# A mixture-of-experts stage: all sixteen experts on every token, or the two chosen ones on rows sorted through DRAM

**Trace summary.** One profiled execution on the slowest core, in us unless ns is written; L12 is line 12 of the kernel. 1 busy time (PEld: TensorE's weight loads), 2 busy tenths in 40 slices (PEclk: granted clock), 3 DMA queues, 4 the chain that ended last, 5 costly groups with the idle time before them and its releaser, 6 DMA issues.

```text
span 1003.1 us, 20181 instructions
## 1 busy us (share of the span) xinstructions
PE 896.2 (89%) x7553; PEld 814.7 (81%) x7553; DVE 639.7 (64%) x975; ACT 402.4 (40%) x690; POOL 519.8 (52%) x376
## 2 busy tenths in 40 slices
PE   5097775999999999999999998999999998988994
PEld 4096774899889998998799987999799877977993
DVE  7112547437965697559954895469855996587553
ACT  1001113245533553445434552355344544454552
POOL 2000212336854585458644864458545865686774
PEclk9597766999999999999999999999999998999997
DMA  5665151053004400351015200440000000000000
GB/s 83 69 83 61 21 59 20 9 58 33 2 10 54 52 2 11 35 57 16 10 19 59 31 2 12 52 55 2 10 1 2 10 10 1 8 3 9 2 10 18
DMA packets 43267, 26.60 MB, mean 27 GB/s; under 512 B 20106, under 2 KB 42906, under 8 KB 43162
## 3 DMA queue, kind: packets, MB, share of 16 engines
q1 hardware_dynamic: 43162, 25.16, 20.8%
HBM read 21.81 MB, written 3.34 MB: 25 GB/s over the span
## 4 chain that ended last, share of the span: by engine, by line
PE 64%; DVE 16%; issue 8%; SPq 5%; DMA 4%; POOL 2%; ACT 1%; DVEq 0%; POOLq 0%; ACTq 0%
PE expert_ps L704 26%; PE hidden_ps L688 13%; PE front L474 10%; DMA xt<-in_x 4%; SPq L355 4%; DVE shared L1106 4%; PE front L584 3%; PE front L630 3%; PE front L567 2%; DVE shared L981 2%; PE front L647 2%; PE front L617 1%; PE front L676 1%; PE front L605 1%; DVE shared L1052 1%
## 5 line engine op out<-in xcount | busy, mean ns | idle before, releaser
L704 PEld LDWEIGHTS expert_ps<-w2s,shared 128*102 128x102 f32 x4096 | 448.5, 171 | 62.0 <-DVE shared L1106 18.2
L1173 POOL TENSOR_TENSOR shared<-shared 102x512 f32<-102x512 f32 x224 | 324.6, 1449 | 255.5 <-DVE shared L1106 249.5
L704 PE MATMUL expert_ps<-w2s,shared 128*102 128x64 f32 x4096 | 439.0, 251 | 13.2 <-DVE shared L1106 13.0
L778 ACT ACTIVATE shared<-hidden_ps,b1s 128x408 f32<-128x408 f32 x512 | 304.9, 604 | 359.2 <-PE hidden_ps L688 357.6
L1106 DVE TENSOR_TENSOR shared<-expert_ps,shared 102x512 f32<-102x512 f32 x256 | 175.5, 686 | 204.7 <-PE expert_ps L704 185.2
L688 PE MATMUL hidden_ps<-x2T,w1s 128*128 128x408 f16 x1024 | 262.0, 339 | 10.2 <-ACT shared L778 8.0
L474 PE MATMUL front<-wemb,xt 96*112 96x128 f32 x448 | 97.4, 382 | 32.9 <-DMA xt<-in_x 32.9
L1153 POOL TENSOR_TENSOR st<-st,mhalf 102x16 f32<-102x16 f32 x24 | 69.8, 2909 | 101.4 <-DVE st L932 99.9
L474 PEld LDWEIGHTS front<-wemb,xt 96*112 96x112 f32 x448 | 95.0, 306 | 33.5 <-issue 29.2
L688 PEld LDWEIGHTS hidden_ps<-x2T,w1s 128*128 128x128 f16 x1024 | 97.6, 112 | 25.1 <-ACT shared L778 12.7
L1163 POOL TENSOR_TENSOR shared<-hL,ba_b 102x1024 f32<-102x1024 f32 x8 | 20.8, 2600 | 94.8 <-DVE hL L962 94.8
(11 more groups left out here) (188 smaller groups left out, 877.5 us busy)
## 6 DMA issues: line engine op xcount, KB each, us to landing
xt<-in_x SPq DMA_DIRECT2D x48, 196.0 KB
xt<-in_x SPq DMA_DIRECT2D x48, 192.5 KB
out<-shared SPq DMA_DIRECT2D x16, 204.0 KB
shared<-in_L_ffn_w SPq DMA_DIRECT2D x1, 512.0 KB, 5.8
w2s<-in_L_ffn_w SPq DMA_DIRECT2D x1, 512.0 KB, 5.8
shared<-const_iota SPq DMA_DIRECT2D x1, 392.0 KB, 3.1
shared<-const_pos SPq DMA_DIRECT2D x1, 392.0 KB
hL<-in_txt SPq DMA_DIRECT2D x16, 8.0 KB, 1.9
```

Source lines behind the costliest of these rows:

```text
L704: m = mm(O[0:TOK, u % 2, 128 * c + D * (n % 2):128 * c + D * (n % 2 + 1)], hid[:, n % 4, TOK * c:TOK * (c + 1)], w2s[:, n % EXPERTS, :], s ...
L778: act.activation(hid[:, n % 4, :], Z[:, n % 2, 0:GROUP], ACT.Relu, bias=b1s[:, n % EXPERTS:n % EXPERTS + 1]).then_inc(sems["hidden"], 1)
L1173: tt(a, a, tmp[:, (7 * g + ep) % TMPS], ALU.add).then_inc(sems["added"], 1)
```

**Starting point.**

| | before |
|---|---|
| time, median of 3 runs | 1011.41 us (1004.66 to 1014.78) |
| span of the profiled execution | 1003.1 us |
| mean granted TensorE clock | 0.942 |
| TensorE busy | 896.2 us, 89% |
| TensorE weight loads | 814.7 us, 81% |
| VectorE busy | 639.7 us, 64% |
| GpSimd busy | 519.8 us, 52% |
| ScalarE busy | 402.4 us, 40% |
| chain that ended last | PE 64%, DVE 16%, issue 8%, SPq 5%, DMA 4%, POOL 2% |
| HBM read, written | 21.81 MB, 3.34 MB |

**Reference program.**

```python
h = _L0_tok_ref(x, ...)                       # patch embedding, 3 graph layers, projection
h = jnp.concatenate([h, txt], axis=1)         # (16, 816, 64)
h = h + _L0_attn_ref(_layernorm(h), ...)
h = h + _L0_ffn_ref(_layernorm(h), ...)

def _L0_ffn_ref(x, gate_w, gate_b, w1, b1, w2, b2, gamma, beta):
    topk_vals, topk_idx = jax.lax.top_k(x @ gate_w + gate_b, 2)
    topk_w = jax.nn.softmax(topk_vals, axis=-1)
    h = jax.nn.relu(jnp.einsum('bsh,ehf->bsef', x, w1) + b1)      # e = 16, f = 128
    expert_out = jnp.einsum('bsef,efh->bseh', h, w2) + b2
    sel = jnp.take_along_axis(expert_out, topk_idx[:, :, :, None], axis=2)
    y = x + jnp.sum(topk_w[..., None] * sel, axis=2)
    return (y - mean(y)) / jnp.sqrt(var(y) + EPS) * gamma + beta
```

**Modification.** The experts work on the chosen tokens alone. Per pair there are 2 x 1632 rows (each token twice), sorted by expert and padded to blocks of 128 rows of one expert: at most 41 blocks.

- After the gating, TensorE ranks each token within its expert (17 small matmuls of the picks), and VectorE works out for each token and choice the row it gets (`where`), and for each block its expert.
- GpSimd scatters the tokens (two f16 parts, 256 bytes a row) into a DRAM buffer with 32 indirect transfers of 102 rows per pair. One transfer in two parts brings the sorted rows back, 128 partitions x 41 blocks; TensorE turns them.
- Per block: one hidden product (two parts, 128 columns) with the weights of the block's expert, addressed by a register; a ReLU; one output product. The outputs go to DRAM in 6 transfers, and GpSimd gathers them back, 32 indirect transfers of 102 rows per pair. VectorE weighs and adds the two.
- The tables are one now: a period has 128 slots, and a pair goes through graph, attention, experts and final work over some 480 slots, so that up to four pairs are under way. The program is unrolled, with no loop. x2, x2T, the gates and `yn` have one set now; `where`, the block owners, the gate values and `hres` three.

```diff
-TMPS = 3
-STEPS = 4 * EXPERTS
+CHUNKS = 2 * NC
+BLOCK = 128
+BLOCKS = (2 * 2 * SEQ + EXPERTS * (BLOCK - 1)) // BLOCK
+PER_BANK = 8
+BANKS = -(-BLOCKS // PER_BANK)
+HIDS = 4
+SETS = 3
+PERIOD = 128
...
+ATTENTION = (
+    ("ln_sum", "dve", 0, 128), ("ln_sub", "dve", 0, 128), ("ln_square", "act", 0, 132), ("ln_var", "dve", 0, 132),
+    ("hbeta", "pool", 0, 128), ("ln_rstd", "pool", 0, 132), ("ln_apply", "dve", 0, 138), ("x1_turn", "pe", 0, 142),
...
+    ("attn_bias", "dve", 0, 172), ("ln_square", "act", 1, 178), ("ln_var", "dve", 1, 178),
+    ("ln_rstd", "pool", 1, 178), ("res_gamma", "dve", 0, 180), ("ln_apply", "dve", 1, 186),
...
+    ("ln_var", "dve", 2, 198), ("ln_rstd", "pool", 2, 198), ("ln_apply", "dve", 2, 206), ("x2_hi", "dve", 0, 206),
...
+    ("top2_exp", "act", 0, 228), ("top2_c", "dve", 0, 228), ("ranks", "pe", 0, 230), ("places", "dve", 0, 232),
...
+EXPERT = tuple(("scatter", "pool", i, 240 + 2 * i) for i in range(2 * CHUNKS)) + (
+    ("sorted", "sp", 0, 304),
+) + tuple((what, where, g, 312 + 2 * g) for g in range(BANKS) for what, where in (("turn", "pe"), ("turned_copy", "act"))
+) + (("owner_ids", "pe", 0, 322),) + tuple(
+    (what, where, j, 324 + j) for j in range(BLOCKS + 2) for what, where in (("expert", "pe"), ("hidden_relu", "act"))
+) + tuple((what, where, g, 328 + PER_BANK * (g + 1)) for g in range(BANKS)
+          for what, where in (("y_copy", "act"), ("y_store", "sp")))
+
+FINAL = tuple(("gather", "pool", i, 384 + 2 * i) for i in range(2 * CHUNKS)) + tuple(
+    (what, where, b, slot + 32 * b) for b in range(2) for what, where, slot in (
+        ("combine", "dve", 420), ("f_sum", "dve", 424), ("f_sub", "dve", 426), ("f_square", "act", 430),
+        ("f_var", "dve", 432), ("f_rstd", "pool", 433), ("f_gamma", "dve", 434), ("f_apply", "dve", 438),
+        ("f_residual", "dve", 444), ("store", "sp", 446),
+    ))
...
+        def run(name, step, setup_step=None):
+
+            pairs, once = at(GRAPH + ATTENTION + EXPERT + FINAL, name), at(WEIGHTS, name)
+            for n in range(SLOTS):
+                for p in range(PAIRS):
+                    for what, idx in pairs.get(n - PERIOD * p, ()):
+                        step(what, idx, p)
+                for what, idx in once.get(n, ()):
+                    setup_step(what, idx)
...
+                elif what == "sorted":
+                    after(sp, "scattered", p, 16 * 2 * CHUNKS)
+                    after(sp, "xs_turned", p, 0)
+                    after(sp, "y_stored", p, 0)
+                    src = xs_d.rearrange("(p j) f -> p j f", j=BLOCKS)
+                    sp.dma_start(xs[:, 0:HEAD, :], src[:, 0:HEAD, :]).then_inc(sems["xs_a"], 16)
+                    sp.dma_start(xs[:, HEAD:, :], src[:, HEAD:, :]).then_inc(sems["xs_b"], 16)
...
                 elif what == "x1_turn":
                     after(pe, "normed", p, 1)
+                    after(pe, "base", p, 0)
...
+                elif what == "owner_ids":
+                    after(pe, "owners_ready", p, 2)
+                    for j0 in range(0, BLOCKS, 32):
+                        j1 = min(j0 + 32, BLOCKS)
+                        _, ids = nc.values_load_multi_w_load_instructions(
+                            owner_id[0:1, p % SETS, j0:j1], engines=(mybir.EngineType.PE,), min_val=0,
...
+            def hidden(p, j):
+
+                k = p * BLOCKS + j
+                after(pe, "xsT_ready", p, j // PER_BANK + 1)
+                after(pe, "hidden", p, j - 1)
                 for part in range(2):
+                    m = mm(Z[:, k % 2, 0:BLOCK], w1s[:, part, bass.ds(owners_now[j], 1), :].rearrange("p o f -> p (o f)"),
+                           xsT[:, j, :], start=(part == 0), stop=(part == 1))
                 m.then_inc(sems["hidden_ps"], 1)
...
+            def outputs(p, j):
...
+                mm(O[:, g % 2, D * q:D * (q + 1)], hid[:, k % HIDS, :],
+                   w2s[:, bass.ds(owners_now[j], 1), :].rearrange("p o d -> p (o d)"), start=True, stop=True
+                   ).then_inc(sems["outputs_ps"], 1)
...
+                elif what == "hidden_relu":
+                    if idx < BLOCKS:
+                        k = p * BLOCKS + idx
...
+                        act.activation(hid[:, k % HIDS, :], Z[:, k % 2, 0:BLOCK], ACT.Relu,
+                                       bias=b1b[:, p % SETS, idx:idx + 1]).then_inc(sems["hidden"], 1)
...
+                elif what == "combine":
+                    b = idx
+                    after(dve, f"gathered_{b}", p, 16 * CHUNKS)
+                    for k in range(2):
+                        tt(yg[:, k, b], yg[:, k, b], bc(gk[:, p % SETS, k, NC * b:NC * (b + 1)], D), ALU.mult
+                           ).then_inc(sems["weighed"], 1)
+                    after(dve, "weighed", p, 2 * b + 2)
+                    tt(ys[:], yg[:, 0, b], yg[:, 1, b], ALU.add).then_inc(sems["joined"], 1)
+                    after(dve, "joined", p, b + 1)
+                    tt(ys[:], ys[:], base[:, p % 2, b], ALU.add).then_inc(sems["summed"], 1)
...
-                        tt(a, a, tmp[:, (7 * g + ep) % TMPS], ALU.add).then_inc(sems["added"], 1)
...
+                elif what == "scatter":
+                    k, c = divmod(idx, CHUNKS)
+                    if idx == 0:
+                        after(pool, "places", p, 12)
+                        after(pool, "x2_parts", p, 2)
...
+                    pool.indirect_dma_start(
+                        out=xs_d, out_offset=bass.IndirectOffsetOnAxis(ap=where[:, p % SETS, idx:idx + 1], axis=0),
+                        in_=x2s[:, c % NC, c // NC].rearrange("p u d -> p (u d)"), in_offset=None
+                        ).then_inc(sems["scattered"], 16)
+                elif what == "gather":
+                    b, k, c = idx // CHUNKS, idx // NC % 2, idx % NC
+                    if idx == 0:
+                        after(pool, "y_stored", p, 16 * BANKS)
+                    if idx % CHUNKS == 0:
+                        after(pool, "joined", p - 1, b + 1)
+                    i = CHUNKS * k + NC * b + c
+                    pool.indirect_dma_start(
+                        out=yg[:, k, b, c], out_offset=None, in_=ys_d,
+                        in_offset=bass.IndirectOffsetOnAxis(ap=where[:, p % SETS, i:i + 1], axis=0)
+                        ).then_inc(sems[f"gathered_{b}"], 16)
```

More of the change, by code:

```diff
@@ L107, in build, with at @@
+def at(table, where):
+    out = {}
+    for what, engine, idx, slot in table:
+        if engine == where:
+            out.setdefault(slot, []).append((what, idx))
+    return out
 def build(nc, x, txt, W_embed, b_embed, W_gcn, b_gcn, W_out, b_out, edges, Wqkv, Wout, bout, ga, ba,
-          gate_w, gate_b, w1, b1, w2, b2, gf, bf, c_ident, c_iota, c_mask, c_pos, out):
+          gate_w, gate_b, w1, b1, w2, b2, gf, bf, c_ident, c_iota, c_mask, c_pos, c_before, c_block, out):
     E = edges.shape[1]
@@ L168, in build @@
         ef = sb("ef", [EP, 2, EC])
-        shared = [[sb("shared_0", [128, EC * NODES]), 0], [sb("shared_1", [128, 10216]), 0]]
+        shared = [[sb("shared_0", [128, EC * NODES]), 0], [sb("shared_1", [128, 11904]), 0]]
         alone = []
@@ L187, in over @@
             n = int(np.prod(shape[1:])) * (4 if dt == F32 else 2) // 4
-            for area in shared:
-                if area[1] + n <= area[0].shape[1]:
-                    return carve(area, shape, dt)
+            if shared[0][1] + n <= shared[0][0].shape[1]:
+                return carve(shared[0], shape, dt)
             alone.append(sb(f"alone_{len(alone)}", shape, dt))
@@ L202, in build @@
         dinv = carve(shared[1], [TB, NODES])
+        iota16 = carve(shared[1], [128, NODES], F16)
         for area in shared:
@@ L213, in build @@
         xt = sb("xt", [KE, GRID, GRID * PATCH])
+        xs = carve(shared[1], [128, BLOCKS, 2 * D], F16)
+        xsT = carve(shared[1], [128, BLOCKS, BLOCK], F16)
+        ysb = xs.rearrange("p j f -> p (j f)").bitcast(F32).rearrange("p (j d) -> p j d", d=D)
+        yg = carve(shared[1], [TOK, 2, 2, NC, D])
+        base = carve(shared[1], [TOK, 2, 2, NC, D])
+        hid = carve(shared[1], [FF, HIDS, BLOCK])
+        ys = carve(shared[1], [TOK, NC, D])
+        fxc = carve(shared[1], [TOK, NC, D])
+        fin = carve(shared[1], [TOK, 2, NC, D])
         X = over([TB, NB, 2 * D])
@@ L232, in build @@
         zT = ET
-        yn = over([TOK, NC, 2, D])
-        x2s = over([TOK, NC, 2, 2, D], F16)
+        yn = x1
         lg = over([TOK, 2 * NC, EXPERTS])
+        gate = lg
         lg2 = over([TOK, 2 * NC, EXPERTS])
@@ L238, in build @@
         ohot = over([TOK, 2, 2 * NC, EXPERTS])
-        tv = sb("tv", [TOK, 10, 2 * NC])
+        tv = sb("tv", [TOK, 7, 2 * NC])
         gT = over([128, 2, TOK])
[L242 to L252, removed]
+        x2T = over([128, 2, SEQ], F16)
+        picked = over([TOK, CHUNKS, EXPERTS], BF16)
+        ranked = lg2
+        chosen = hit
+        need = sb("need", [TOK, EXPERTS], I32)
```

(225 more changed lines are left out.)

229 lines of the change are left out of this document (111 added, 118 removed), and 10 rows, old and new, of tables (ATTENTION, WEIGHTS).

**Predicted.** TensorE was taken to bound the old kernel, GpSimd's order the changed one. 173 us before the last seven periods, 7 x 123, a 109 us tail and 7 us of remaining allowance, including setup, gave 1150 us, range 985 to 1290.

**After the run.** New time over old: 1.357, so slower.

The changed kernel takes 1367.99 us (median of 5 runs, 1364.67 to 1377.41), the kernel before 1009.25 us on the same occasions: a ratio of 1.357, with a 95% interval of 1.350 to 1.364. The profiled execution spans 1375.6 us. The direction was forecast; the size was not, the time lies 78 us above the top of the range.

What follows compares the result with a forecast made beforehand.

Steps and rivals of the forecast that it cites:

- TensorE bounded the kernel and the change frees it: Dense expert stage: TensorE busy 104.95 of 107.5 us per pair; the change takes most of the stage's 66 us away.
- The work that is left: New expert stage on TensorE: 41 blocks of one hidden and one output product, with turns, 20 to 25 us per pair.
- The price of a transfer: GpSimd's indirect transfers: about 1.0 us to issue one, estimated from adds of 973 and 1449 ns.
- The chain that sets the period: GpSimd's order: 58 transfers, 7 us of roots and adds, then 58 us from second root to next placing; 123 us.
- The sum: Whole kernel: 173 us before the last seven periods, 7 x 123, 109 tail and 7 us, together 1150 us.
- The tail of the last pair: After the last period: 64 transfer issues and about 45 us of loads, blocks, stores and normalization, 109 us.
- The strongest way to the other side: Transfers issue in 0.5 us or less, GpSimd hides behind attention, period near 98 us, about 943 us; faster given 0.29.

**Why the prediction was right in kind and wrong in size.**

**The main cause.** The change makes the kernel slower because GpSimd has to issue 64 indirect transfers per pair of images, about 1.4 us each from start to start, and 58 of them stand in GpSimd's order ahead of a step of the next pair's attention: the second of its three reciprocal roots, 2.9 us of GpSimd. With the same moves made by plain transfers of another queue, and every matmul kept, the kernel took 984.26 us instead of 1367.99. With the transfers on GpSimd but the 32 gathers moved behind that root, and the final work behind them, it took 1166.57 us. So of the 384 us between 1368 and 984, the order is worth about 201 us (24.5 us of it already come when only VectorE's final work is moved later), and having indirect transfers on GpSimd at all about 182 us. How much of these 182 us belongs to the engine and how much to the indirect addressing was not separated.

**TensorE bounded the kernel and the change frees it: right, and it did not help.** TensorE was busy for 104.95 of 107.5 us before, and for 87.3 of 152.9 us after.

**The work that is left, 20 to 25 us of TensorE per pair: too low at the clock that was granted.** In the last pair's blocks and turns, 1272 to 1312 us, TensorE was busy for 33 us at a granted clock of 0.50; the 41 blocks alone, one every 0.64 us, make 26. It did not decide the time: with the plain transfers the same work fitted into a period of 100.2 us.

**The price of a transfer, about 1.0 us: the step that failed.** No row priced it, and it was bounded from GpSimd's adds. A transfer measured 1.39 to 1.42 us from start to start, 1.1 busy and 0.30 between, and with a few longer ones the 58 averaged 1.45. That is 58 x 0.45 = 26 us per period ahead of the root. With half the rows in each the time was the same (1367.28 us), so the number of rows moved could not have told it.

**The chain that sets the period, 58 transfers, 7 us of roots and adds, and 58 us from the root to the next placing (the step that gives each token its row): right in its structure.** In the period from 455 us the stretch up to the second root was forecast as 65 us and took 91.05, all of the miss by the price; the root's input had been ready for 10.7 us, so GpSimd's order held it, as forecast. The stretch from there to the next placing was forecast as 58 and took 61.9, and 48.5 to 61.9 over six periods, 56.3 on average. That the mean came so near is partly luck: it holds a wait of VectorE for the last gather, 13.0 to 14.9 us in four of the periods and 5.5 in two, that the forecast did not have, and without that wait, with the final work later, it took 50.5 us on average.

**The sum.** Forecast and measured, in us: up to the first placing 180 and 190; seven periods 7 x 123 = 861 and 997; behind the last placing 109 and 188. The three differences, 10, 136 and 79, make the whole miss of 225 us on the profiled 1375.6 us. In the six periods with gathers the stretch up to the root was 92.1 us on average instead of 65, 163 us in all; the rest of these periods and the first one, 106.8 us without gathers, gave back 26.

**The tail of the last pair, 109 us: a second step that failed.** It counted 64 transfers of the last pair alone. But 24 gathers of the pair before stand between its scatters in the table: the sorted rows could be fetched only 81 us after the placing, where 32 transfers had been counted. Those 24 are 34 us, the price of the 64 others 26 us, and the blocks, stores and normalization took about 64 us instead of 45.

**The strongest way to the other side, 943 us if a transfer issued in 0.5 us or less: its condition did not hold.** Its picture of the rest was good within 5%: with plain transfers from another queue the time was 984.26 us and the period 100.2 us, against 98 forecast. The range was too narrow at the top: it gave no room for a price two fifths above the estimate, multiplied by 58 and by the periods.

**Where the gain of the smaller expert stage went.** Even without GpSimd's share the period falls only from 107.5 to 100.2 us. Working 41 x 128 = 5,248 rows instead of 16 x 1,632 = 26,112 frees TensorE, but the program lets TensorE begin the attention of a pair only when that of the pair before is done. With the plain transfers, a pair's attention ran from its first root at 297.3 us to its last step at 394.5, 97 us, and the next pair's first root started at 399.8: that chain fills the period. That suggests that the dense experts had run beside a chain nearly as long as their period; it was not tested in the kernel before. Which step of the chain to shorten was not tried.

**What to carry to other kernels.**

An indirect transfer of 51 or 102 rows cost GpSimd the same 1.1 us and a gap of 0.30: count instructions, not bytes, and multiply by the periods and by the tail before giving up dense work for sparse. Ask next what stands behind them in that engine's order; a root of 2.9 us stood here behind 58 transfers, some 84 us, and moving the 32 gathers behind it, with the work that waits for them, gave back 201 us with no instruction saved. Dense work that runs beside another stage's chain of waits is worth only what the period falls when it goes: here 7 us of 107.5.

**What the runs showed of the hardware that was not expected.**

- The issue price was the same for both numbers of rows tried: 1109 ns for scatters of 102 rows, 1105 ns of 51, 1205 ns for gathers of either, and 0.30 us between two transfers in both.
- A transfer right behind a root on GpSimd takes longer: 2.08 us at 480.81, behind the attention's root (102x16), and 1.61 us at 544.56, behind the smaller root of the final normalization (102x8, at 542.66), instead of 1.1.
- A series of transfers can land late: the last gather of a period was issued by 558.9 us and VectorE was released at 569.6, while the median from issue to landing is 2.6 us. Image loads and the load of the sorted rows ran at that time. The last image load was issued at 878.8 us; in the two periods after it the sorted rows were still loaded (at 995.1 and 1135.7 us), but VectorE was released 1.5 us after the last gather's issue (1011.3 to 1012.8) instead of 9 to 11. So the delay goes with the image loads; no run left them out alone.
- TensorE's granted clock was lower in the kernels in which it idled more: 0.942 before, 0.644 in the changed kernel, 0.728 with the plain transfers. In a wait of the last pair, from 1192 to 1272 us, TensorE was busy for 3.33 us and the clock stood at 0.52, near the lower of its two levels (1.2 of 2.4 GHz); in the 40 us behind it, it was busy for 33 us and the clock was still 0.50.
